# Attention and a 4096-step scan: pairs outermost with K streamed, three key tiles between turns to V, sums totalled by DMA, and the scan's u stacked on SiLU's result

## The chip, the cores and the metric

The kernel runs on one core of one Trainium2 chip. The metric is the device time of one execution in microseconds (us). The kernel before takes 2481.6 us, the median of three runs (2481.53 to 2481.61).

## The reference, cut to what matters

`x` is 4096 x 512, `ctx` 3202 x 512; there are 8 heads of 64, and all data is fp32.

```python
x = layernorm(builder_state, g1, beta1); base_n = layernorm(base_state, g1, beta1)
x = residual + mha(x, base_n, W_qkv, b_qkv, W_o, b_o)   # 8 heads, softmax over 3202 keys
xn = layernorm(x, g2, beta2)
U = (xn @ W_in.T + b_in) @ Bmat                         # 4096 x 64
def step(s, u_t):
    s = silu(s @ A.T) + u_t
    return (s, s)
states = scan(step, 0, U)                               # 4096 steps
x = residual + states @ Cmat + (program_probs.mean(1) @ W_prog.T + b_prog)
```

## The kernel before, in words

The program is written out by hand for each engine, and semaphores tie the engines together. It has four parts.

**Projections** (to about 330 us of the profile): Q, K and V are made in groups of 256 rows. An fp32 value is held as a high and a low part (F32R), so that a product needs three cheap passes. Q goes to DRAM (`q_scratch`); K (`kk`, both parts, all four head pairs) and V (`v`) stay in SBUF.

**Attention** (about 330 to 2240 us): 32 units, `u` = a block of 512 queries times a pair of heads, pairs innermost. Keys are 26 tiles of 128. For each key tile `scores` makes eight matmuls in four pairs, the two heads side by side on 64 rows each: high by high (L1068), low by high (L1070), high by low (L1072), and the negated row maximum (L1074). ScalarE takes the exponential (`exp_tile`, L535) of both heads' banks into a slot of `pt`; banks alternate between even and odd tiles, so the scores of tile t wait until the exponential of t - 2 is done. `pv` multiplies the slot with V in full fp32 (L1084), on tiles of 128 rows by 64 columns. One round `j` of the loop is two tiles: scores of 2j and 2j + 1, then `pv` of the two tiles before.

The row maxima of the next unit are made in the same rounds: `maxima` (L982, two matmuls; L987, four short ones, for the last 130 keys) writes banks 4 and 5, `take_max` on VectorE (L699, L702) reduces them, and each maxima product waits for the reduction of the one before (`max_taken`). There are 26 of them in a unit: in each round one ahead of the scores (`M_BEFORE`), one behind them (`M_AFTER`), and number 24 in the middle of round 9 (`M_MID`). `turn_max` (L996) transposes the result once a unit.

The softmax's sums are added tile by tile outside TensorE: 19 tiles by GpSimd into `accp` (L402), 7 by an accumulating DMA into `acc1` (`D_TILES`, L414). `total` on VectorE (L771) adds the two, `spread_sum` (L1094) spreads the sums over the partitions, `invert` and `scale_o` on VectorE divide, and the result goes to DRAM in two parts.

**Output projection, second layernorm and U** (to about 2393 us): `project` (L1142), `turn2`, `finish` (L1160), `take_u`.

**Scan** (about 2393 to 2444 us): the 4096 steps are cut into 256 chains of 16. A first pass starts all chains at zero, a second starts each with the end of its neighbour; a check then compares the ends, and a sequential loop is there for the case that they differ too much. A step is a matmul by A (L1190, in two halves of 128 chains), SiLU on ScalarE (L603) and the addition of u on VectorE (L872, L883), each waiting for the one before. Then the states are multiplied with Cmat and the rows are stored (to 2481 us).

The order of TensorE's work in a round is this code:

```python
for m in M_BEFORE[j]: maxima(u + 1, m, M_ORDER.index(m))
scores(u, 2 * j)
for m in M_MID[j]: maxima(u + 1, m, M_ORDER.index(m))
scores(u, 2 * j + 1)
for m in M_AFTER[j]: maxima(u + 1, m, M_ORDER.index(m))
pv(u, 2 * j - 2)
pv(u, 2 * j - 1)
```

## Time and profile before

| | |
|---|---|
| median of 3 runs | 2481.6 us |
| the profiled execution's own time | 2483.46 us |
| its span, first to last instruction | 2481.4 us |
| TensorE busy | 2396.4 us, 97% |
| GpSimd busy | 1703.1 us, 69% |
| VectorE busy | 1503.1 us, 61% |
| ScalarE busy | 1102.3 us, 44% |
| mean granted TensorE clock | 0.977 |

PE is TensorE's matmuls, PEld its weight loads, DVE VectorE, ACT ScalarE, POOL GpSimd, SP the engine that issues most DMAs. A matmul's record reaches from its start to its modelled end, and matmuls overlap, so steps are best read from one start to the next. "[0.38 <-DVE mx_part L699]" behind a row says that the engine was idle for 0.38 us ahead of it and what ended that. `x2` means that two records stand in one row.

### The profile page before, as it was taken

The numbers are of one execution on the slowest core, as the hardware profiler recorded it, in microseconds if no ns is written. First come the engines' busy times: TensorE is split into PE (matmuls) and PEld (weight loads), VectorE is DVE, ScalarE is ACT, GpSimd is POOL, SyncE is SP. The second block draws the span as 40 slices with busy tenths as digits, with TensorE's granted clock in tenths as the row PEclk, the third lists the DMA queues.
The fourth block names the chain that finished last, engine by engine and source line by source line (L and its number), as shares of the span: only waits on it lengthen the run. The fifth ranks groups of instructions, "written<-read, shape, count | busy, mean of one in ns | idle before, by whom it ended". The sixth has DMA issues, their size and how long they took to land.

```text
span 2481.4 us, 36866 instructions
## 1 busy us (share of the span) xinstructions
PE 2396.4 (97%) x14960; PEld 1404.0 (57%) x14960; DVE 1503.1 (61%) x2022; ACT 1102.3 (44%) x1383; POOL 1703.1 (69%) x943
## 2 busy tenths in 40 slices
PE   7999989999999999999999999999999999998986
PEld 7998855555555555555555555555555555545754
DVE  5765446666666666666666666666666666626645
ACT  3654334444444444444444444444444444442333
POOL 1200058888888888888888888888888888883301
PEclk9999999999999999999999999999999999999976
DMA  6640023333333333333333333333333333345513
GB/s 223 208 154 9 1 52 71 83 77 80 82 77 80 89 87 77 77 77 77 85 77 77 85 78 84 78 85 78 84 78 80 83 77 85 79 107 191 186 44 136
DMA packets 102347, 225.71 MB, mean 91 GB/s; under 512 B 7585, under 2 KB 40481, under 8 KB 101538
## 3 DMA queue, kind: packets, MB, share of 16 engines
q0 software_dynamic: 32256, 117.45, 23.8%
q1 hardware_dynamic: 69922, 105.91, 12.5%
q8 instruction: 118, 1.93, 0.3%
q14 instruction: 51, 0.42, 0.1%
HBM read 63.95 MB, written 41.94 MB: 43 GB/s over the span
## 4 chain that ended last, share of the span: by engine, by line
PE 89%; DVE 4%; DMA 3%; issue 2%; ACT 1%; POOL 1%; SPq 0%; ACTq 0%; DVEq 0%; POOLq 0%
PE ps L1084 30%; PE ps L982 10%; PE ps L1068 7%; PE ps L1072 7%; PE ps L1074 7%; PE ps L1070 7%; PE ps L948 4%; PE ps L1142 3%; PE ps L966 3%; PE ps L956 3%; DMA sums<-sums 2%; DVE mx_part L699 2%; PE ps L1160 1%; PE ps L930 1%; PE ps L1094 1%
## 5 line engine op out<-in xcount | busy, mean ns | idle before, releaser
L402 POOL TENSOR_TENSOR sums<-sums 128x1024 f32<-128x1024 f32 x576 | 1407.6, 2444 | 98.7 <-ACT sums L535 52.6
L699 DVE TENSOR_REDUCE mx_part<-ps 128x2 f32<-128x1024 f32 x768 | 941.1, 1225 | 669.7 <-PE ps L982 669.7
L535 ACT ACTIVATE sums<-ps 128x1024 f32<-128x1024 f32 x800 | 790.8, 1024 | 1027.0 <-PE ps L1074 904.9
L1084 PE MATMUL ps<-sums,v 128*64 128x512 f32 x3328 | 806.1, 605 | 0.0
L1084 PEld LDWEIGHTS ps<-sums,v 128*64 128x64 f32 x3328 | 201.8, 136 | 378.8 <-issue 273.3
L982 PE MATMUL ps<-kk,qh 64*128 64x512 f32 x1536 | 349.8, 450 | 4.9 <-DVE mx_part L699 4.4
L1068 PE MATMUL ps<-qh,kk 64*128 64x512 f32 x1664 | 334.7, 398 | 5.3 <-ACT sums L535 5.0
L982 PEld LDWEIGHTS ps<-kk,qh 64*128 64x128 f32 x1536 | 144.0, 184 | 334.2 <-DVE mx_part L699 260.2
L1072 PE MATMUL ps<-ql,kk 64*128 64x512 f32 x1664 | 329.2, 392 | 0.0
L1070 PE MATMUL ps<-qh,kk 64*128 64x512 f32 x1664 | 328.8, 391 | 0.0
L1074 PE MATMUL ps<-sh,ones_row 64*128 64x512 f32 x1664 | 327.9, 389 | 0.0
L414 POOL DMA_DIRECT2D sums<-sums x192 | 167.8, 874 | 23.8 <-ACT sums L535 20.2
L1068 PEld LDWEIGHTS ps<-qh,kk 64*128 64x128 f32 x1664 | 157.5, 186 | 36.9 <-ACT sums L535 14.0
L1072 PEld LDWEIGHTS ps<-ql,kk 64*128 64x128 f32 x1664 | 157.5, 185 | 35.7
L1074 PEld LDWEIGHTS ps<-sh,ones_row 64*128 64x128 f32 x1664 | 156.9, 185 | 35.9
L1070 PEld LDWEIGHTS ps<-qh,kk 64*128 64x128 f32 x1664 | 157.6, 185 | 32.8
L399 POOL COPY sums<-sums 128x1024 f32<-128x1024 f32 x32 | 33.2, 1037 | 166.5 <-DVE sums L771 145.9
L391 POOL MEMSET sh<- 128x512 f32 x2 | 1.0, 530 | 187.2 <-PE ps L966 187.2
L777 DVE RECIPROCAL ps<-ps 128x128 f32<-128x128 f32 x128 | 121.4, 953 | 10.2 <-PE ps L1094 10.2
L1142 PE MATMUL ps<-wo_hl,og 128*128 128x512 f32 x384 | 98.4, 407 | 4.2 <-DVE x L839 4.2
L435 POOL TENSOR_TENSOR xb<-xb,bo 128x512 f32<-128x512 f32 x32 | 40.3, 1283 | 85.2 <-DMA xb<-x 85.2
L771 DVE TENSOR_REDUCE sums<-sums 128x512 f32<-128x1024 f32 x64 | 79.6, 1246 | 17.4 <-DMA sums<-sums 17.4
(147 smaller groups left out, 1819.5 us busy)
## 6 DMA issues: line engine op xcount, KB each, us to landing
sums<-sums POOLq DMA_DIRECT2D x224, 512.0 KB, 4.6
q_scratch<-kk SPq DMA_DIRECT2D x32, 512.0 KB, 4.0
o_scratch<-ost SPq DMA_DIRECT2D x32, 512.0 KB, 2.9
og<-o_scratch SPq DMA_DIRECT2D x32, 512.0 KB, 4.6
xs<-x SPq DMA_DIRECT2D x16, 512.0 KB, 6.2
qh<-q_scratch SPq DMA_DIRECT2D x32, 256.0 KB, 6.5
ql<-q_scratch SPq DMA_DIRECT2D x32, 256.0 KB, 6.3
xb<-x SPq DMA_DIRECT2D x16, 512.0 KB, 5.8
```

The lines of the kernel that those rows point to most:

```text
L402: nc.gpsimd.tensor_tensor(accp[:, :], accp[:, :], pt[:, n % PT_SLOTS], ALU.add).then_inc(added_p, 1)
L414: nc.gpsimd.dma_start(acc1[:, :], pt[:, n % PT_SLOTS], accum_op=ALU.add).then_inc(added_d, 16)
L535: nc.scalar.activation(pt[:, n % PT_SLOTS], src, ACT.Exp, scale=SCALE).then_inc(exped, 1)
L699: nc.vector.tensor_reduce(mx_part[:, m % QT, :, m // QT], src, AX_X, ALU.max).then_inc(max_taken, 1)
L777: nc.vector.reciprocal(ps[:, 7, c], ps[:, 7, c]).then_inc(rden_ready, 1)
L982: ins = mm(ps[:, bank, :], q[r, (m % QT) * P:(m % QT + 1) * P], kk[r, p, 0, a:a + QB], start=True, stop=True)
L1068: mm(ps[:, b + h, :], kk[r, p, 0, key], qh[u % 3][r, :], start=True, stop=False)
L1070: mm(ps[:, b + h, :], kk[r, p, 1, key], qh[u % 3][r, :], start=False, stop=False)
L1072: mm(ps[:, b + h, :], kk[r, p, 0, key], ql[u % 2][r, :], start=False, stop=False)
L1074: ins = mm(ps[:, b + h, :], ones_row[r, :], sh[u % 2][r, :], start=False, stop=True)
L1084: ins = mm(ps[HD * h:HD * (h + 1), 6, :], v[:, t, f:f + HD], pt[:, n % PT_SLOTS, h * QB:(h + 1) * QB], start=(t == 0), stop=(t == NT - 1))
L1142: ins = mm(ps[:, 2 + t, :], og[:, d % 2, a, k, rows], wo_hl[:, b, k], start=(i == 0), stop=(i == len(PASSES) - 1))
```

## The change

- Units run with the head pair outermost (`unit`), pairs in the order 2, 3, 0, 1. Only two pairs of K stay in SBUF: the pairs 0 and 1 are stored to DRAM while they are made (`store_k`, 26 DMAs) and loaded back (`load_k`, 8 DMAs) into the slots of pairs 2 and 3 when those are done with.
- The room goes to seven `pt` slots instead of four, and to two accumulators each for GpSimd and for the DMA.
- The 26 key tiles are worked in `BATCHES` of 2, 3, 3, ... 3: nine blocks of the product with V in a unit, where there were thirteen. Three maxima products stand in a batch: one ahead, one in the middle of the second tile, one behind the third. The product with the maxima's row (now `score_shift`) is a part of its own, and `turn_max` stands at the start of a unit.
- 9 tiles of a unit are added by DMA, 17 by GpSimd; `total` is gone, and one more accumulating DMA (`send_sum`) adds GpSimd's sum to the DMA's.
- The scan keeps v = SiLU's result, and u under it on the other 64 partitions, and multiplies both at once with A stacked twice: A(v + u). VectorE adds u only for the states of the second pass, behind the chain. There are 31 steps instead of 32. `take_u` copies u twice. The check sums one product instead of two.

```diff
-M_BEFORE = [[2 * j] for j in range(NJ - 1)] + [[25]]
-M_MID = [[24] if j == 9 else [] for j in range(NJ)]
-M_AFTER = [[2 * j + 1] for j in range(NJ - 1)] + [[]]
-M_ORDER = [m for j in range(NJ) for m in M_BEFORE[j] + M_MID[j] + M_AFTER[j]]
-
-D_TILES = [4, 8, 11, 14, 17, 20, 23]
+BATCHES = [(0, 2)] + [(3 * i - 1, 3 * i + 2) for i in range(1, 9)]
+
+PAIR_ORDER = [2, 3, 0, 1]
+K_PARTS = 4
+
+D_TILES = [2, 5, 8, 11, 13, 16, 19, 21, 24]
 P_TILES = [t for t in range(NT) if t not in D_TILES]
-PT_SLOTS = 4
+PT_SLOTS = 7
...
+def unit(w):
+
+    return w % BLOCKS, PAIR_ORDER[w // BLOCKS]
+
+
+def k_slot(w):
+
+    return PAIRS - 2 + w // BLOCKS % 2
...
+            def store_k(g):
+                for p in (0, 1):
+                    sp.wait_ge(k_ready, FC * g + (p + 1))
+                    keys = slice(g * GW, (g + 1) * GW)
+                    sp.dma_start(k_scratch[p][:, :, keys], kk[:, p, :, keys].bitcast(F32)).then_inc(k_stored, 16)
+
+            def load_k(pi, part):
+                sp.wait_ge(k_stored, 32 * C_G)
+                keys = slice(part * KPAD // K_PARTS, (part + 1) * KPAD // K_PARTS)
+                sp.dma_start(kk[:, pi, :, keys].bitcast(F32), k_scratch[PAIR_ORDER[pi]][:, :, keys]).then_inc(k_loaded, 16)
...
-                    nc.gpsimd.tensor_tensor(accp[:, :], accp[:, :], pt[:, n % PT_SLOTS], ALU.add).then_inc(added_p, 1)
+                    nc.gpsimd.tensor_tensor(acc[:, :], acc[:, :], pt[n % PT_SLOTS][:, :], ALU.add).then_inc(added_p, 1)
...
+            def send_sum(u):
+
+                pool.wait_ge(added_p, len(P_TILES) * (u + 1))
+                pool.wait_ge(added_d[u % 2], 16 * ((len(D_TILES) + 1) * (u // 2 + 1) - 1))
+                nc.gpsimd.dma_start(accd[u % 2][:, :], accp[u % 2][:, :], accum_op=ALU.add).then_inc(added_d[u % 2], 16)
...
-            for k in range(2 * LCH):
+            for k in range(2 * LCH - 1):
+                if k == 2 * LCH - 2:
+                    act.wait_ge(cmp_step, 1)
                 for h, c in scan_halves():
                     act.wait_ge(z_done, 2 * k + (h + 1))
-                    nc.scalar.activation(sg[:, c], ps[SD:2 * SD, h, 0:NCH // 2], ACT.Silu).then_inc(silu_done, 1)
+                    out_ = v_next[:, 0, c] if k == LCH - 1 else v_steps[:, (k + 1) % LCH, c]
+                    nc.scalar.activation(out_, ps[0:SD, h, 0:NCH // 2], ACT.Silu).then_inc(silu_done, 1)
...
-            def total(u, h):
-                dve.wait_ge(added_d, 16 * len(D_TILES) * (u + 1))
-                dve.wait_ge(added_p, len(P_TILES) * (u + 1))
-                nc.vector.tensor_reduce(acc0[:, h * QB:(h + 1) * QB], half(sums[:, PT_SLOTS + 1:], h), AX_X, ALU.add)\
-                    .then_inc(summed, 1)
...
-            for h, c in scan_halves():
-                nc.vector.memset(st[:, 0, c], 0.0).then_inc(st_ready, 1)
-
+            nc.vector.memset(v_steps[:, 0, :], 0.0).then_inc(st_ready, 1)
+
+            dve.wait_ge(silu_done, 2 * (LCH - 1))
+            nc.vector.tensor_copy(end1, v_steps[:, LCH - 1, :]).then_inc(cmp_step, 1)
...
+                dve.wait_ge(silu_done, 2 * (LCH + k))
+                nc.vector.tensor_tensor(s_steps[:, k, :], v_steps[:, k, :], u_steps[:, k, :], ALU.add).then_inc(st_ready, 1)
...
+            rows = (slice(0, HD), slice(HD, 2 * HD))
+
+            def score_half(u, t, second):
+
+                n, p = NT * u + t, k_slot(u)
+                if not second:
+                    if t == 0:
+                        pe.wait_ge(qh_loaded[u % 3], 16 * (u // 3 + 1))
+                        pe.wait_ge(ql_loaded[u % 2], 16 * (u // 2 + 1))
+                    wait(pe, exped, n - 1)
+                b, key = 2 * (t % 2), slice(t * P, (t + 1) * P)
+                for h, r in enumerate(rows):
+                    if second:
+                        mm(ps[:, b + h, :], kk[r, p, 0, key], ql[u % 2][r, :], start=False, stop=False)
+                    else:
+                        mm(ps[:, b + h, :], kk[r, p, 0, key], qh[u % 3][r, :], start=True, stop=False)
+                if not second:
+                    for h, r in enumerate(rows):
+                        mm(ps[:, b + h, :], kk[r, p, 1, key], qh[u % 3][r, :], start=False, stop=False)
+
+            def score_shift(u, t):
+
+                b = 2 * (t % 2)
                 if t == 0:
                     pe.wait_ge(shift_ready, u + 1)
-                    pe.wait_ge(qh_loaded[u % 3], 16 * (u // 3 + 1))
-                    pe.wait_ge(ql_loaded[u % 2], 16 * (u // 2 + 1))
...
-                for j in range(NJ):
+                for i, (a, z) in enumerate(BATCHES):
+                    if i == 0:
+                        if u > 0:
+                            turn_max(u)
+                        for t in (0, 1):
+                            score_half(u, t, False)
+                            score_half(u, t, True)
+                            if t == 0 and ahead:
+                                maxima(u + 1, 0)
+                        for t in (0, 1):
+                            score_shift(u, t)
+                        if ahead:
+                            maxima(u + 1, 1)
+                        if u > 0:
+                            pv(u - 1, NT - 1)
+                        continue
+                    last = i == len(BATCHES) - 1
                     if ahead:
-                        for m in M_BEFORE[j]:
-                            maxima(u + 1, m, M_ORDER.index(m))
-                    scores(u, 2 * j)
-                    if ahead:
-                        for m in M_MID[j]:
-                            maxima(u + 1, m, M_ORDER.index(m))
-                    scores(u, 2 * j + 1)
-                    if ahead:
-                        for m in M_AFTER[j]:
-                            maxima(u + 1, m, M_ORDER.index(m))
-                        if j == NJ - 1:
-                            turn_max(u + 1)
-                    if j > 0:
-                        pv(u, 2 * j - 2)
-                        pv(u, 2 * j - 1)
-                    elif u > 0:
-                        pv(u - 1, NT - 2)
-                        pv(u - 1, NT - 1)
-                    if j == 2 and u > 0:
+                        maxima(u + 1, a)
+                    for t in range(a, z):
+                        score_half(u, t, False)
+                        if ahead and t == a + 1:
+                            maxima(u + 1, a + 1)
+                        if ahead and last and t == a + 2:
+                            maxima(u + 1, a + 2)
+                        score_half(u, t, True)
+                        score_shift(u, t)
+                    if ahead and not last:
+                        maxima(u + 1, a + 2)
+                    for t in range(0 if i == 1 else a - 1, z - 1):
+                        pv(u, t)
+                    if i == 2 and u > 0:
                         spread_sum(u - 1)
...
-            for k in range(2 * LCH):
+            pe.wait_ge(u_ready, X_G)
+            pe.wait_ge(st_ready, 1)
+            for k in range(2 * LCH - 1):
                 for h, c in scan_halves():
-                    pe.wait_ge(st_ready, 2 * k + (h + 1 if k < LCH else h + 3))
-                    states = st[:, k % 2, c] if k < LCH else s_from[:, k - LCH, c]
-                    mm(ps[:, h, 0:NCH // 2], at_sb[:, :], states, start=True, stop=True).then_inc(z_done, 1)
-            pe.wait_ge(cmp_step, 3)
-            for k in (0, 1):
-                ins = mm(ps[0:1, 2 + k, 0:NCH], ones[0:SD, 0:1], sq[:, k], start=True, stop=True)
-            ins.then_inc(sums_done, 1)
+                    wait(pe, silu_done, 2 * (k - 1) + (h + 1))
+                    mm(ps[0:SD, h, 0:NCH // 2], at_sb[:, :], uv_steps[:, k % LCH, c], start=True, stop=True)\
+                        .then_inc(z_done, 1)
```

TensorE in the middle of a unit. Names: `kk` is K, `qh`, `ql` the high and low part of Q, `sh` the row of maxima, `sums` before and `pt` after hold the exponentials. Before, from the scores of a round's second tile on:

```order
L1068 MATMUL ps<-qh_64,kk 128x512 [waits exped]
L1068 MATMUL ps<-qh_64,kk 128x512
L1070 MATMUL ps<-qh_64,kk 128x512 x2
L1072 MATMUL ps<-ql_68,kk 128x512 x2
L1074 MATMUL ps<-sh_70,ones_row 128x512 x2
L982 MATMUL ps<-kk,qh_65 128x512 [waits max_taken]
L982 MATMUL ps<-kk,qh_65 128x512
L1084 MATMUL ps<-sums,v 64x512 [waits exped]
L1084 MATMUL ps<-sums,v 64x512
L1084 MATMUL ps<-sums,v 64x512 [waits exped]
L1084 MATMUL ps<-sums,v 64x512
L982 MATMUL ps<-kk,qh_65 128x512 [waits max_taken]
```

After, from the middle of a batch's second tile on (L987 is `maxima`, L1076, L1079 and L1074 the score pairs, L1087 the row of maxima):

```order
L1079 MATMUL ps<-qh_66,kk 128x512 x2
L987 MATMUL ps<-kk,qh_64 128x512 [waits max_taken]
L987 MATMUL ps<-kk,qh_64 128x512
L1074 MATMUL ps<-ql_67,kk 128x512 x2
L1087 MATMUL ps<-sh_69,ones_row 128x512 x2
L1076 MATMUL ps<-qh_66,kk 128x512 [waits exped]
L1076 MATMUL ps<-qh_66,kk 128x512
L1079 MATMUL ps<-qh_66,kk 128x512 x2
L1074 MATMUL ps<-ql_67,kk 128x512 x2
L1087 MATMUL ps<-sh_69,ones_row 128x512 x2
L987 MATMUL ps<-kk,qh_64 128x512 [waits max_taken]
L987 MATMUL ps<-kk,qh_64 128x512
```

Before, two maxima products have eight pairs or a V block between them. Now the second and third of a batch have six pairs between them, and so have the first and second.

TensorE where one unit ends and the next begins. Before (L996 is `turn_max`, L1084 `pv`):

```order
L1074 MATMUL ps<-sh_69,ones_row 128x512 x2
L996 MATMUL ps<-ident,mxp 65x128 [waits o_scaled,max_ready]
L996 MATMUL ps<-ident,mxp 65x128 x3
L1084 MATMUL ps<-sums,v 64x512 [waits exped]
L1084 MATMUL ps<-sums,v 64x512
L1084 MATMUL ps<-sums,v 64x512 [waits exped]
L1084 MATMUL ps<-sums,v 64x512
L982 MATMUL ps<-kk,qh_65 128x512 [waits qh_loaded_1,max_taken]
L982 MATMUL ps<-kk,qh_65 128x512
```

After, the end of the first batch of a unit (L1097 is `pv`):

```order
L1074 MATMUL ps<-ql_68,kk 128x512 x2
L1087 MATMUL ps<-sh_70,ones_row 128x512 [waits shift_ready]
L1087 MATMUL ps<-sh_70,ones_row 128x512 x3
L987 MATMUL ps<-kk,qh_65 128x512 [waits max_taken]
L987 MATMUL ps<-kk,qh_65 128x512
L1097 MATMUL ps<-pt_71,v 64x512 [waits exped]
L1097 MATMUL ps<-pt_71,v 64x512
L987 MATMUL ps<-kk,qh_65 128x512 [waits max_taken]
L987 MATMUL ps<-kk,qh_65 128x512
```

The transposes have gone ahead of the unit's first scores, and the unit's second and third maxima products have only one tile of V between them.

VectorE in the scan, before (L872 and L883 are the additions of the two passes, L887 to L892 belong to the check):

```order
L867 MEMSET work 64x128 [waits u_ready]
L867 MEMSET work 64x128
L872 TENSOR_TENSOR work<-work,su 64x128 [waits silu_done] x32
L875 COPY work<-work 64x256 [waits st_ready]
L876 MEMSET su 64x1
L879 COPY su<-work 64x127
L879 COPY su<-work 64x128
L883 TENSOR_TENSOR su<-work,su 64x128 [waits silu_done] x32
L887 TENSOR_TENSOR work<-su,work 64x256 [waits st_ready]
L889 TENSOR_TENSOR work<-work 64x256 [waits cmp_step]
L890 TENSOR_TENSOR work<-su 64x256
L892 COPY work<-ps 1x256 [waits sums_done]
```

After (L892 is the addition for the states, L894 to L906 the check):

```order
L886 MEMSET su 64x256 [waits u_ready]
L889 COPY work<-su 64x256 [waits silu_done]
L892 TENSOR_TENSOR s_all<-su,u_high 64x256 [waits silu_done] x16
L894 TENSOR_TENSOR work<-su,work 64x256
L897 TENSOR_TENSOR work<-s_all 64x256 [waits st_ready]
L899 TENSOR_TENSOR work<-work 64x256 [waits cmp_step]
L901 SCALAR_TENSOR_TENSOR work<-work 64x256 [waits cmp_step]
L904 TENSOR_REDUCE flag_f<-ps 1x1 [waits sums_done]
L906 TENSOR_SCALAR flag<-flag_f 1x1 [waits cmp_step]
```

The additions of the first pass and the copies between the passes are gone; those of the second pass now write a tensor that the scan doesn't read.

## Rows read from the trace of the kernel before

**Rows 1.** The page, part 4: the chain that ended last, by engine, whole span.
```profile
PE 89%; DVE 4%; DMA 3%; issue 2%; ACT 1%; POOL 1%; SPq 0%; ACTq 0%; DVEq 0%; POOLq 0%
```

**Rows 2.** The windows: busy us (x instructions) by engine, PEclk, DMA share, GB/s.
```profile
190.00:300.00 110.00, 110.00 (x693) 95.44 (x693) 59.09 (x143) 45.26 (x82) 0.00 (x0) 1.00 0.02 6
480.00:2200.00 1720.00, 1703.13 (x10864) 879.18 (x10862) 1067.23 (x976) 787.09 (x840) 1470.15 (x783) 1.00 0.37 81
2394.30:2418.80 24.50, 18.67 (x62) 13.97 (x61) 11.71 (x32) 8.74 (x33) 0.00 (x0) 0.50 0.00 1
```

**Rows 3.** The timeline of TensorE, one round: start us, us, line, xcount.
```profile
1003.71 0.50 PE L982 MATMUL ps<-kk,qh 64*128 64x512 f32 x2
1004.05 0.40 PE L1068 MATMUL ps<-qh,kk 64*128 64x512 f32 x2
...
1005.88 0.41 PE L982 MATMUL ps<-kk,qh 64*128 64x512 f32 x2
1006.22 1.94 PE L1084 MATMUL ps<-sums,v 128*64 128x512 f32 x8
1008.09 0.50 PE L982 MATMUL ps<-kk,qh 64*128 64x512 f32 x2
```

**Rows 4.** The chain of waits: two spreads of sums, one unit apart.
```profile
1057.66 0.86 PE ps L1094 x4
...
1116.79 0.86 PE ps L1094 x4
```

**Rows 5.** The timeline of all engines around the extra maximum of round 9.
```profile
1025.59 0.51 PE L982 MATMUL ps<-kk,qh 64*128 64x512 f32 x2
...
1026.14 1.23 DVE L699 TENSOR_REDUCE mx_part<-ps 128x2 f32<-128x1024 f32 x1 [1.08 <-PE ps L982]
...
1026.64 0.40 PE L1074 MATMUL ps<-sh,ones_row 64*128 64x512 f32 x2
1027.08 1.02 ACT L535 ACTIVATE sums<-ps 128x1024 f32<-128x1024 f32 x1 [2.44 <-PE ps L1074]
1027.42 0.30 PEld L987 LDWEIGHTS ps<-kk,qh 64*128 64x128 f32 x4 [0.82 <-DVE mx_part L699]
1027.42 0.44 PE L987 MATMUL ps<-kk,qh 64*128 64x130 f32 x4 [0.38 <-DVE mx_part L699]
```

**Rows 6.** The timeline of TensorE at the end of a unit: turn of the maxima.
```profile
1042.01 0.65 PE L996 MATMUL ps<-ident,mxp 128*65 128x128 f32 x4
```

**Rows 7.** The timeline of TensorE in the last unit: two round starts.
```profile
2203.57 0.50 PE L1068 MATMUL ps<-qh,kk 64*128 64x512 f32 x2
...
2207.48 0.50 PE L1068 MATMUL ps<-qh,kk 64*128 64x512 f32 x2
```

**Rows 8.** DMA issues: size and median us from issue to landing.
```profile
sums<-sums POOLq DMA_DIRECT2D x224, 512.0 KB, 4.6
```

**Rows 9.** The timeline of all engines behind the last exponential.
```profile
2228.95 1.11 ACT L532 ACTIVATE sums<-ps,small 128x1024 f32<-128x1024 f32 x1
...
2229.83 5.41 POOL L402 TENSOR_TENSOR sums<-sums 128x1024 f32<-128x1024 f32 x2
...
2238.72 0.30 PEld L1094 LDWEIGHTS ps<-sums,ones 128*64 128x64 f32 x4 [7.11 <-DVE sums L771]
```

**Rows 10.** The timeline of all engines, one step of the scan.
```profile
2396.62 0.93 PEld L1190 LDWEIGHTS ps<-work,at_sb 64*128 64x128 f32 x4 [0.63 <-DVE work L872]
...
2397.46 0.27 ACT L603 ACTIVATE work<-ps 64x128 f32<-64x128 f32 x1 [0.86 <-PE ps L1190]
2397.76 0.80 DVE L872 TENSOR_TENSOR work<-work,su 64x128 f32<-64x128 f32 x2 [0.76 <-ACT work L603]
...
2398.19 1.22 PE L1190 MATMUL ps<-work,at_sb 64*128 64x128 f32 x4 [0.34 <-DVE work L872]
```

**Rows 11.** The chain of waits behind the scan: start us, us, what.
```profile
2444.05 0.28 ACT work L603
...
2446.34 1.88 PE ps L1193 x4
```

303 lines of the change are left out of this document (138 added, 165 removed).

## The prediction

> **What bounds the kernel now.** I read the chain of waits first: TensorE holds 89% of it [rows 1]. The stage windows then say where the time lies and at which clock: the attention loop is nearly the whole span, TensorE is busy 1703 of 1720 us there at granted clock 1.00, and only the scan runs at the lower level, 0.50, 1.2 GHz [rows 2]. So the loop is priced by the order of TensorE's instructions, and the scan by its latencies.
>
> One round of the loop handles two key tiles. From one first maxima product (L982) to the next it takes 1008.09 - 1003.71 = 4.38 us [rows 3]. The steps inside are starts of matmul pairs. Inside a run of score and maxima pairs the step is 1.83/8 = 0.23 (L1068 at 1004.05 to L982 at 1005.88). Two tiles of the product with V take 1.87 (1006.22 to 1008.09), and the two steps at the borders, 0.34 behind the turn back (1003.71 to 1004.05) and 0.34 into V (1005.88 to 1006.22), are 0.11 too long each. Ten pair steps at 0.23 and eight V matmul records in four steps of 0.43 would be 4.03, so what I call a turn, out to V and back, costs **0.34 us**. Thirteen rounds, a spread of sums and a turn of the maxima make a unit (one head pair by 512 queries) of 1116.79 - 1057.66 = 59.13 us [rows 4].
>
> The loop has one regular wait of TensorE. All maxima products write the same two banks, so each waits until VectorE has reduced the one before. At the extra maximum in round 9 the product starts at 1025.59, VectorE at 1026.14 for 1.23, and the next maxima product at 1027.42 [rows 5]. **From start to start two maxima products can't be closer than 1.83 us.** The last score pair began at 1026.64, so without the wait the product would have started at 1026.87: 0.55 late. The whole round is 1.0 us long where four short pairs need 0.28, so this wait costs about 0.75 a unit. In all other rounds the two maxima stand 2.2 us apart (1003.71 to 1005.88 and on to 1008.09, [rows 3]): no wait.
>
> **The change, part by part.**
>
> *Fewer turns.* Nine V blocks a unit for thirteen: -4 x 0.34 = -1.36 us. The extra maximum of round 9 is gone as such: -0.75. Number and kind of matmuls stay. A unit without any wait would be 59.13 - 1.36 - 0.75 = 57.0 us.
>
> *Three maxima in a stretch without V.* A three-tile batch is maximum M1, four pairs, two pairs, M2, two pairs, four pairs, M3, then V. Unhindered, M2 would start 0.34 + 6 x 0.23 = 1.72 behind M1 and M3 at 0.34 + 13 x 0.23 = 3.33. By the 1.83 rule they start at 1.83 and 3.66. V follows at 0.34 unhindered, but a matmul whose weight load had to wait is not overlapped with the one ahead: in [rows 5] load and matmul of the late one start together. I add 0.1 for that, so V comes 3.66 + 0.43 - 3.33 - 0.34 = **0.42 us** late. Without the 0.1 it is 0.32, my lower bound. That is more than a batch gains: half a turn, 0.17 against one and a half old rounds. Whole batch: 3.66 + 0.43 + V of three tiles (1.87 + 2 x 0.43 = 2.73) = 6.82, against 1.5 x 4.38 = 6.57 before. Seven batches: 7 x 0.42 = 2.94 us. The last batch has two tail maxima, whose reduction is short; only its second maximum is late: 0.2.
>
> *Start of a unit.* The first maximum and the second are six steps apart, 6 x 0.23 = 1.38: 0.45 late. Then one tile of V lies between the second and the third, 0.43 + 1.0 = 1.43: 0.4 late. Together 0.83. The turn of the maxima moves from ahead of V to behind it; its block of four short matmuls (0.65 at 1042.01, [rows 6]) stays at that.
>
> *The third tile's scores* reuse the banks of the first, so they wait for its exponential. The last pair of a tile starts at 1026.64, ScalarE at 1027.08 for 1.02 us [rows 5]: released 1.5 us behind that last pair. In a batch that is 1.03 + 1.5 = 2.53; TensorE, already held by M2, would load there at 2.4. Cost 0.03 at most, taken as nothing since M3's release covers it. In the last unit no maxima hold TensorE, and this wait shows bare: a round of two tiles is 2207.48 - 2203.57 = 3.91 there [rows 7], the load would go at 1.7 and goes at 2.3, about 0.46 net in each of eight batches, 3.7 against 1.4 gained by the turns: **+2.3**.
>
> *Sum of a unit:* 2.94 + 0.2 + 0.83 - 1.36 - 0.75 = **+1.86 us, for 31 units +57.7**. Bounds by the same rows: without the 0.1 at any late load it is 7 x 0.32 + 0.1 + 0.65 - 2.11 = +0.9 (+27); with 0.2 at each of the nine (the load's own 0.3 in [rows 5] would be the most) it is +2.8 (+86).
>
> *Totals by DMA.* Each unit loses two VectorE reductions and gains an accumulating DMA; landing takes 4.6 us [rows 8]. Inside the loop it must land before the second V block behind, some 15 us: hidden. GpSimd gets 17 additions for 19 and seven buffers for four, so it waits less; it isn't in the chain. At the end it is bare. Before, the last additions begin at 2229.83 for 5.41, VectorE's totals follow, and the spread starts at 2238.72, 8.7 behind 2230, where the last exponential ends [rows 9]. Now the DMA of tile 24 goes off about 0.6 behind that exponential and lands at 5.2, the one addition left (2.7) is done by then, and the sum's own DMA lands 4.6 and its issue later, about 10.4 behind 2230: **+1.7** (between -1 and +4).
>
> *K streamed.* 26 stores and 8 loads on SP's queue. The stores are queued between loads of x in the projections, where the DMA engines are 2% busy from 190 to 300 us [rows 2]; each waits for keys that are done a group earlier than the slot of x it is queued ahead of. The loads have eight units each. Nothing; if that cover were gone it is one or two landings, under 10 us. The fourth exponential waits for the last store, issued near 322 and needed near 340: nothing.
>
> *Scan.* From TensorE's start to ScalarE's is 0.84 (2396.62 to 2397.46), to VectorE's 0.30 more (2397.76), to TensorE's next start 0.43 (2398.19): 1.56 us [rows 10], 32 times. The stacked product takes VectorE out; ScalarE's result releases TensorE some 0.02 later than it did VectorE: 0.84 + 0.32 = **1.16**, 31 times. TensorE's own work in a step, 0.93 of weight loads for both halves, still fits. Before, the first SiLU starts at 2397.46 - 2 x 1.56 = 2394.34 and the last ends at 2444.33 [rows 10, 11]; now the first starts 0.5 later (a second copy of u ahead of the table load) and the last ends at 2394.8 + 30 x 1.16 + 0.7 = 2430.3: -14.0. The check behind it loses half of the 1.88 us of its product [rows 11] and two of three small steps, and gains two of the same length: -1.4. **-15.4** (between -9, if ScalarE's scattered write costs double, and -17).
>
> *Sum:* 57.7 + 2.3 + 1.7 - 15.4 = **+46.3 us**. The profiled execution took 2483.46 (span 2481.4), the median run 2481.6, 0.1% less; I put the sum on the median: **2528 us**.
>
> **The rivals.** (A) The forecast, 2528; own range 2497 to 2552.
>
> (B) The late weight load costs nothing. If a maxima product's weights are loaded while the wait lasts, M2 and M3 are late only by VectorE's time, and each gap shrinks by 0.11: 0.21 a batch, 1.5 + 0.1 + 0.6 for a unit, +0.2 with the gains, so +7 + 2 + 2 - 15 = -4: 2478. Against it: in [rows 5] the load of the product that waits starts when the wait ends, 1027.42, and not in the 0.5 us before. The Trainium skill, "TensorE: Matmul & The Clock Gate" (The mechanism, Part 3), says that TensorE pulls weight loads ahead of matmuls in flight when their row group is free; by that rule, taken to hold for a load that waits for a semaphore too, the time would be 2478 and not 2528. Here the trace does not agree: the load at 1027.42 came with its matmul.
>
> (C) The other side: faster. One mechanism: VectorE's release comes earlier in the new order than in round 9. At a chain of 1.72 instead of 1.83 a unit's gain and loss are about +0.35 and the scan's 15 us pay for it; at 1.6 no maximum waits, a unit is 2.1 shorter, and the time is 2481.6 - 65 + 4 - 15 = 2405. For it speaks only that there is one place to read the chain from; against it that VectorE's 1.23 alone is two thirds of it.
>
> (D) Worse: exponentials are held up by buffers. A unit now has ten accumulating DMAs in a row, each waiting for the one before; where two lie two tiles apart, 4.4 us, they are closer than a landing of 4.6 [rows 8] and its issue. Seven buffers cover some 15 us, so I expect nothing; one microsecond a unit would be 2559.
>
> **How the numbers follow.** (A) 0.74, (B) 0.09, (C) 0.07, (D) 0.10. The likeliest gives 2528. The range takes (A)'s upper end and comes down a little below its lower one, towards (B), and leaves two in ten outside: 2490 to 2552. Within 0.2% (about what a measurement of this kernel can tell from no change, 2476.6 to 2486.6) lies the larger part of (B): 0.06. Faster: (C) and the rest of (B), 0.09. Slower: 0.85.
>
> **What would show it.** In the loop: waits of the maxima products for VectorE at two places in every batch, each pair of starts 1.83 apart, a batch of 6.8 us, a unit of 61.0; nine V blocks and TensorE's busy share down although its work is the same. Scan steps of 1.16 and ScalarE released by TensorE alone. The spread of the last sums about 10 us behind the last exponential. Wrong would be: a batch under 6.57 (then the maxima didn't wait, C or B), a unit over 62 with ScalarE waiting for DMA (D), a scan step over 1.3.

## The result, and the profile after

| | time, us | range of the runs |
|---|---|---|
| before, beside it | 2481.6 | 2481.5 to 2483.4 (4) |
| changed | **2524.0** | 2523.3 to 2524.9 (4) |

The ratio is 1.0169, with a 95% interval of 1.0152 to 1.0187: the change made the kernel slower by 42.4 us. Forecast were 46.3 and 2528, and the time lies in the range. The profiled execution of the changed kernel took 2523.8 us, its span is 2521.9, against 2481.4 before.

The page of the changed kernel, the chain that ended last, by engine, and the windows of the two stages that bear on it (columns as in [rows 2]):

```profile
PE 92%; DVE 4%; issue 1%; ACT 1%; POOL 1%; DMA 1%; POOLq 0%; SPq 0%; ACTq 0%; DVEq 0%
```

```profile
190.00:300.00 110.00, 110.00 (x698) 95.69 (x697) 57.84 (x140) 44.59 (x81) 0.00 (x0) 1.00 0.13 44
480.00:2200.00 1720.00, 1706.18 (x10618) 841.84 (x10616) 995.53 (x905) 783.59 (x819) 1367.39 (x791) 1.00 0.50 108
```

Beside [rows 1, 2]: TensorE has more of the chain, and in 1720 us of the loop it gets through 10,618 matmul records where it got through 10,864. The clock is the same, 1.00. The busy share is no guide here: it rose from 1703 to 1706 us, although TensorE does the same work more slowly. The record of a pair that comes late or behind V is longer (0.50 for 0.39), so a part of such waits counts as work. The stores of K show from 190 to 300 us (DMA share 0.13, before 0.02), where TensorE is busy throughout as before.

The timeline of TensorE, one batch of three tiles, and then its weight loads and VectorE in the same batch (columns as in [rows 5]):

```profile
1026.87 0.50 PE L987 MATMUL ps<-kk,qh 64*128 64x512 f32 x2
...
1028.36 0.40 PE L1079 MATMUL ps<-qh,kk 64*128 64x512 f32 x2
1028.70 0.50 PE L987 MATMUL ps<-kk,qh 64*128 64x512 f32 x2
...
1030.21 0.39 PE L1087 MATMUL ps<-sh,ones_row 64*128 64x512 f32 x2
1030.53 0.49 PE L987 MATMUL ps<-kk,qh 64*128 64x512 f32 x2
1030.95 2.80 PE L1097 MATMUL ps<-pt,v 128*64 128x512 f32 x12
1033.68 0.50 PE L987 MATMUL ps<-kk,qh 64*128 64x512 f32 x2
```

```profile
1028.69 0.19 PEld L987 LDWEIGHTS ps<-kk,qh 64*128 64x128 f32 x2 [0.37 <-DVE mx_part L748]
...
1029.42 0.19 PEld L1076 LDWEIGHTS ps<-qh,kk 64*128 64x128 f32 x2 [0.19 <-ACT pt L579]
...
1030.53 0.19 PEld L987 LDWEIGHTS ps<-kk,qh 64*128 64x128 f32 x2 [0.35 <-DVE mx_part L748]
```

```profile
1027.42 1.23 DVE L748 TENSOR_REDUCE mx_part<-ps 128x2 f32<-128x1024 f32 x1 [1.06 <-PE ps L987]
1029.24 1.23 DVE L748 TENSOR_REDUCE mx_part<-ps 128x2 f32<-128x1024 f32 x1 [0.60 <-PE ps L987]
1031.06 1.23 DVE L748 TENSOR_REDUCE mx_part<-ps 128x2 f32<-128x1024 f32 x1 [0.59 <-PE ps L987]
```

This is the batch that the forecast described: the three maxima at 1026.87, 1028.70 and 1030.53, 1.83 apart both times, V at 0.42 behind the third (forecast 0.43), the next batch at 1033.68. A batch takes 6.81 us (forecast 6.82). The loop of waits is all there: product 1026.87, VectorE 1027.42 to 1028.65, product 1028.70. VectorE stands idle 0.6 us in each turn of it, since it waits for the product just as the product waits for it.

At a unit's start the first three maxima stand as follows, in the timeline of TensorE:

```profile
1001.20 0.40 PE L987 MATMUL ps<-kk,qh 64*128 64x512 f32 x2
...
1002.92 0.50 PE L987 MATMUL ps<-kk,qh 64*128 64x512 f32 x2 [0.18 <-DVE mx_part L748]
1003.36 1.08 PE L1097 MATMUL ps<-pt,v 128*64 128x512 f32 x4
1004.75 0.50 PE L987 MATMUL ps<-kk,qh 64*128 64x512 f32 x2 [0.32 <-DVE mx_part L748]
```

The second and the third are 1.83 apart, but the first and the second 1.72. The first follows a score pair here, not a V block, and its record is 0.40 and not 0.50; VectorE starts 0.44 behind it instead of 0.55:

```profile
1001.64 1.23 DVE L748 TENSOR_REDUCE mx_part<-ps 128x2 f32<-128x1024 f32 x1 [3.99 <-PE ps L987]
```

So 1.83 is the distance behind a product that itself came late or behind V, as all three of a batch do; behind one that ran on in the stream it is 1.72, once in a unit.

And two spreads of sums in the chain of waits, which answer to [rows 4]:

```profile
1019.28 0.86 PE ps L1107 x4
1080.22 0.86 PE ps L1107 x4
```

A unit takes 60.94 us here (59.13 before). Measured from the end of one unit's last exponential to that of the next, 30 units of the changed kernel lie between 60.89 and 60.94. Before, the units were not so even: seven of 31 were 59.9 to 61.5 us long instead of 59.13, the last one longest.

The scan, the timeline of all engines in two of its steps, which answers to [rows 10]:

```profile
2451.29 0.71 PEld L1214 LDWEIGHTS ps<-su,at_sb 128*64 128x64 f32 x4 [0.44 <-ACT su L651]
2452.02 0.80 ACT L651 ACTIVATE su<-ps 64x128 f32<-64x128 f32 x2 [0.35 <-PE ps L1214]
2452.44 0.71 PEld L1214 LDWEIGHTS ps<-su,at_sb 128*64 128x64 f32 x4 [0.44 <-ACT su L651]
```

From load to load it is 2452.44 - 2451.29 = 1.15 us, forecast 1.16, before 1.56. The way there is another: from TensorE to ScalarE 0.73 instead of 0.84, but ScalarE's own result, written with a stride of 16 columns, takes 0.42 until TensorE can start, not 0.32.

The end of the loop, the timeline of all engines behind the last exponential (to be held against [rows 9]):

```profile
2272.16 0.88 POOL L449 DMA_DIRECT2D accd<-pt  x1 [1.84 <-DMA accd<-pt]
...
2272.77 2.69 POOL L438 TENSOR_TENSOR accp<-accp,pt 128x1024 f32<-128x1024 f32 x1
...
2273.97 1.12 ACT L576 ACTIVATE pt<-ps,small 128x1024 f32<-128x1024 f32 x1
2275.10 1.57 POOL L459 TENSOR_TENSOR ost<-oraw,ost 128x512 fp32r<-128x512 f32 x1
2276.33 2.64 POOL L438 TENSOR_TENSOR accp<-accp,pt 128x1024 f32<-128x1024 f32 x1
...
2278.62 1.19 POOL L449 DMA_DIRECT2D accd<-pt  x1
...
2285.55 0.88 POOL L455 DMA_DIRECT2D accd<-accp  x1 [3.38 <-DMA accd<-pt]
2293.49 1.98 PE L1107 MATMUL ps<-accd,ones 128*64 128x512 f32 x4 [16.01 <-DMA accd<-accp]
```

The last exponential ends at 2275.09 and the spread starts at 2293.49, 18.4 us later; 8.7 before, forecast 10.4. Here the trace leaves the path of the forecast.

**Where the 40.5 us between the two spans lie.** The exponential that closes the first unit ends 0.5 earlier than before. Then 30 units at 60.92 instead of 59.13 make +53.7; the uneven units of before had cost it 5.1 beyond 59.13 each, which is gone; the last unit takes 58.4 where it took 61.5, -3.1. Behind the last exponential +9.7, and from the last spread to the end -14.2. Sum +40.5.

### The profile page after: what moved, and what is told of

The parts are those of the page before. It is cut to its first block, busy times and chain, and to the rows that moved or that the text cites. A ratio compares the mean times of both kernels' runs of the same rounds, so it can differ in the third digit from the quotient of the medians.

```text
span 2521.9 us, 36752 instructions
## 1 busy us (share of the span) xinstructions
PE 2440.6 (97%) x14954; PEld 1372.4 (54%) x14954; DVE 1426.9 (57%) x1904; ACT 1131.6 (45%) x1397; POOL 1628.6 (65%) x975
## 3 DMA queue, kind: packets, MB, share of 16 engines
q1 hardware_dynamic: 79170, 119.54, 14.4%
## 4 chain that ended last, share of the span: by engine, by line
PE 92%; DVE 4%; issue 1%; ACT 1%; POOL 1%; DMA 1%; POOLq 0%; SPq 0%; ACTq 0%; DVEq 0%
PE ps L1097 28%; PE ps L987 13%; PE ps L1076 8%; PE ps L1074 7%; PE ps L1079 7%; PE ps L1087 7%; PE ps L951 4%; PE ps L1165 3%; DVE mx_part L748 3%; PE ps L969 3%; PE ps L959 3%; PE ps L1214 1%; PE ps L1183 1%; PE ps L933 1%; PE ps L1107 1%
## 5 line engine op out<-in xcount | busy, mean ns | idle before, releaser
L438 POOL TENSOR_TENSOR accp<-accp,pt 128x1024 f32<-128x1024 f32 x512 | 1266.9, 2474 | 118.0 <-ACT pt L579 88.6
L579 ACT ACTIVATE pt<-ps 128x1024 f32<-128x1024 f32 x800 | 801.3, 1025 | 982.0 <-PE ps L1087 957.8
L1097 PE MATMUL ps<-pt,v 128*64 128x512 f32 x3328 | 777.4, 601 | 0.0
L1097 PEld LDWEIGHTS ps<-pt,v 128*64 128x64 f32 x3328 | 213.3, 136 | 386.0 <-issue 307.3
L987 PE MATMUL ps<-kk,qh 64*128 64x512 f32 x1536 | 380.1, 492 | 19.2 <-DVE mx_part L748 19.2
L987 PEld LDWEIGHTS ps<-kk,qh 64*128 64x128 f32 x1536 | 143.2, 183 | 393.5 <-DVE mx_part L748 212.9
L1076 PE MATMUL ps<-qh,kk 64*128 64x512 f32 x1664 | 339.7, 404 | 1.6 <-ACT pt L579 1.6
L1074 PE MATMUL ps<-ql,kk 64*128 64x512 f32 x1664 | 332.2, 395 | 0.0
L449 POOL DMA_DIRECT2D accd<-pt x256 | 230.5, 900 | 152.8 <-ACT pt L579 88.8
L1079 PE MATMUL ps<-qh,kk 64*128 64x512 f32 x1664 | 328.2, 391 | 0.0
L1087 PE MATMUL ps<-sh,ones_row 64*128 64x512 f32 x1664 | 322.7, 390 | 0.0
L1076 PEld LDWEIGHTS ps<-qh,kk 64*128 64x128 f32 x1664 | 156.4, 184 | 78.6 <-ACT pt L579 54.4
L1087 PEld LDWEIGHTS ps<-sh,ones_row 64*128 64x128 f32 x1664 | 157.2, 185 | 33.6
L1074 PEld LDWEIGHTS ps<-ql,kk 64*128 64x128 f32 x1664 | 157.1, 185 | 24.3
L1079 PEld LDWEIGHTS ps<-qh,kk 64*128 64x128 f32 x1664 | 157.2, 185 | 22.2
L455 POOL DMA_DIRECT2D accd<-accp x32 | 28.1, 878 | 130.8 <-DMA accd<-pt 130.8
L1165 PEld LDWEIGHTS ps<-wo_hl,og 128*128 128x128 f32 x384 | 73.5, 198 | 26.5 <-issue 11.8
```

Of the source, the lines that this page charges most:

```text
L438: nc.gpsimd.tensor_tensor(acc[:, :], acc[:, :], pt[n % PT_SLOTS][:, :], ALU.add).then_inc(added_p, 1)
L449: nc.gpsimd.dma_start(acc[:, :], pt[n % PT_SLOTS][:, :], accum_op=ALU.add).then_inc(added_d[u % 2], 16)
L579: nc.scalar.activation(pt[n % PT_SLOTS][:, :], src, ACT.Exp, scale=SCALE).then_inc(exped, 1)
L987: ins = mm(ps[:, bank, :], q[r, (m % QT) * P:(m % QT + 1) * P], kk[r, p, 0, a:a + QB], start=True, stop=True)
L1074: mm(ps[:, b + h, :], kk[r, p, 0, key], ql[u % 2][r, :], start=False, stop=False)
L1076: mm(ps[:, b + h, :], kk[r, p, 0, key], qh[u % 3][r, :], start=True, stop=False)
```

## The experiments

The kernel before stood beside them on the same chip each time, at 2479.5 to 2482.8 us. The runs with both halves and the one with two maxima a round and the last sum on VectorE were made on a second chip, the one without K loads on a third; a difference in time between runs on different chips is sure to some 3 us only. A quiet unit is one of the many of a run that agree within 0.25 us.

| run | time, us | ratio to before, 95% | quiet unit, us | last exponential to last spread, us |
|---|---|---|---|---|
| before | 2481.6 | | 59.13 | 8.7 |
| changed | 2524.0 | 1.0152 to 1.0187 | 60.92 | 18.4 |
| changed, maxima read half | 2459.3 | 0.9891 to 0.9926 | 58.90 | 19.1 |
| before, maxima read half | 2460.4 | 0.9893 to 0.9929 | 58.60 | 8.7 |
| changed, old order of tiles | 2469.7 | 0.9928 to 0.9964 | 59.10 | 21.0 |
| before, new scan | 2465.2 | 0.9913 to 0.9949 | 59.13 | 8.7 |
| changed, two tiles, two maxima a round | 2444.1 | 0.9829 to 0.9859 | 58.30 | 20.6 |
| changed, last sum on VectorE | 2518.4 | 1.0129 to 1.0160 | 60.93 | 11.3 |
| changed, four buffers | 2546.9 | 1.0250 to 1.0278 | 60.93 | 15.0 |
| **before, new scan, two maxima a round** | **2434.9** | 0.9797 to 0.9827 | 58.28 | 8.7 |
| changed, maxima and exponentials half | 2416.7 | 0.9718 to 0.9750 | 56.82 | 21.3 |
| changed, two maxima a round, both half | 2440.9 | 0.9825 to 0.9858 | 58.30 | 20.9 |
| changed, two maxima a round, last sum on VectorE | 2439.1 | 0.9806 to 0.9840 | 58.30 | 13.4 |
| changed, four buffers, no K loads | 2527.5 | 1.0174 to 1.0208 | 60.92 | 14.9 |

### Is it VectorE's reduction that sets the batch?

The changed kernel, but the reduction of a maxima product reads only the first 256 of each head's 512 columns, so the maxima are of half the keys:

```diff
-nc.vector.tensor_reduce(mx_part[:, m % QT, :, m // QT], src, AX_X, ALU.max).then_inc(max_taken, 1)
+nc.vector.tensor_reduce(mx_part[:, m % QT, :, m // QT], src[:, :, 0:QB // 2], AX_X, ALU.max).then_inc(max_taken, 1)
```

> The changed kernel, in which VectorE reduces only the first half of the keys of each full maxima product (256 of 512 columns per head), so the softmax shift is a maximum over about half the keys. Everything else stays. Theory (VectorE's release of the maxima banks sets the batch): the reduction falls from 1.23 to about 0.7 us, two maxima products may then stand 1.3 us apart, less than the 1.38 of the closest pair, and none waits. A batch loses 0.42 and a unit 3.9 us; but the third tile's scores then come at 2.18 behind the batch's start while the first tile's exponential is released at 2.53, so about 0.23 a batch is given back. Unit 59 us, time about 2462. Rival (the loss is in the new layout, the K slots, or more DMA traffic that slows matmuls): the unit stays at 60.9 and the time at 2524.

Measured: 2459.3 us, 64.7 us less, with no other edit. The timeline of TensorE in one batch of that kernel:

```profile
1001.35 0.49 PE L987 MATMUL ps<-kk,qh 64*128 64x512 f32 x2
...
1003.08 0.39 PE L987 MATMUL ps<-kk,qh 64*128 64x512 f32 x2
...
1003.54 0.40 PE L1087 MATMUL ps<-sh,ones_row 64*128 64x512 f32 x2
1003.90 0.49 PE L1076 MATMUL ps<-qh,kk 64*128 64x512 f32 x2
...
1004.93 0.39 PE L987 MATMUL ps<-kk,qh 64*128 64x512 f32 x2
1005.24 2.79 PE L1097 MATMUL ps<-pt,v 128*64 128x512 f32 x12
1007.97 0.50 PE L987 MATMUL ps<-kk,qh 64*128 64x512 f32 x2
```

No maximum waits for VectorE: they are 1.73 and 1.85 apart. But the batch is 6.62, not 6.40 (one and a half rounds less half a turn): the third tile's scores start 0.36 behind the pair ahead instead of 0.23 (1003.54 to 1003.90). What held them, its weight load says:

```profile
1003.89 0.18 PEld L1076 LDWEIGHTS ps<-qh,kk 64*128 64x128 f32 x2 [0.40 <-ACT pt L579]
```

The pair behind this late one starts 0.33 and not 0.23 later (1004.23), so 0.13 of waiting costs 0.23, nearly all that the batch is too long. A second limit lies just below the first: the exponential of the batch's first tile. The same edit in the kernel before shows that there only the one late product of round 9 was at stake:

```diff
-nc.vector.tensor_reduce(mx_part[:, m % QT, :, m // QT], src, AX_X, ALU.max).then_inc(max_taken, 1)
+nc.vector.tensor_reduce(mx_part[:, m % QT, :, m // QT], src[:, :, 0:QB // 2], AX_X, ALU.max).then_inc(max_taken, 1)
```

> The kernel before with the same halved reduction. Theory: only maximum 24 in round 9 waits, about 0.75 us a unit, so the unit goes from 59.13 to 58.4 and the time from 2481.6 to about 2458. Rival (VectorE's share of work slows others in general): a gain like that of the changed kernel, 60 us or more. If both kernels are at about 2460 then, the turns saved and the exponential's wait cancel.

Measured: 2460.4 us, a unit 0.53 shorter. So with VectorE out of the way the new order is 0.3 us a unit behind the old one (58.9 and 58.6), and with it 1.8. Four turns fewer should have put it ahead; where they went the runs with both halves show, below.

### The order of the tiles alone, and the scan alone

First the changed kernel (its K, its buffers, its totals, its scan) with the old order of rounds, maxima and turn:

```diff
-BATCHES = [(0, 2)] + [(3 * i - 1, 3 * i + 2) for i in range(1, 9)]
+M_BEFORE = [[2 * j] for j in range(NJ - 1)] + [[25]]
+M_MID = [[24] if j == 9 else [] for j in range(NJ)]
+M_AFTER = [[2 * j + 1] for j in range(NJ - 1)] + [[]]
```

> The changed kernel with TensorE's and VectorE's old order in the attention loop (two tiles a round, maxima where they were, turn of the maxima at the end of a unit); K streamed, sums by DMA, seven buffers and the new scan stay. Theory (order of the maxima is the whole loss): unit 59.13 again, without the irregular units of the kernel before; 30 x 1.8 = 54 us less than 2524, about 2469, so 12 under the kernel before. Rival (K streaming, more accumulating DMAs or the pair order cost something in the loop): more than 2481.6 minus 15 for the scan plus 10 for the end, that is above 2480.

Measured: 2469.7 us. The order of the tiles costs 2524.0 - 2469.7 = 54.3 us, all of the loss and more. Then the kernel before with nothing but the new scan (its main line):

```diff
-nc.vector.tensor_tensor(st[:, 1 - k % 2, c], sg[:, c], u_steps[:, k, c], ALU.add)
...
+mm(ps[0:SD, h, 0:NCH // 2], at_sb[:, :], uv_steps[:, k % LCH, c], start=True, stop=True)
```

> The kernel before with the new scan alone (u stacked on SiLU's result, 31 steps, shorter check). Theory: step 1.16 instead of 1.56, 15.3 us less, 2466. Rival (the scan's gain depends on the rest, for instance its clock): less than 10 us gained.

Measured: 2465.2 us, 17 less (by the interval 13 to 22). The scan keeps its worth wherever it stands. In its trace the span is 15.7 us shorter, and 14.4 of that lie behind the last spread. Together the two runs also say what streamed K, seven buffers and totals by DMA do in the old order: 2469.7 with them, 2465.2 without. That is no gain, but the traces show two effects that cancel: with them the last exponential ends 12.1 us sooner (2216.6 for 2228.7; no uneven units, and a last unit of 56.0 for 60.2), and from there to the last spread it takes 21.0 instead of 8.7.

### Two tiles a round, and the maxima spread evenly

The reading so far says: maxima in threes are the fault, and round 9 of the kernel before had it too. The changed kernel with two maxima in each of 13 rounds, and the turn of the maxima at the next unit's start, as the change has it:

```diff
-for i, (a, z) in enumerate(BATCHES):
+for j in range(NT // 2):
+    if j == 0 and u > 0:
+        turn_max(u)
...
+        maxima(u + 1, 2 * j)
...
+        maxima(u + 1, 2 * j + 1)
```

> The changed kernel with rounds of two key tiles again, but with exactly two maxima in each of the 13 rounds of a unit and the turn of the maxima at the start of the next unit, as the changed kernel has it. Theory (VectorE's release of the maxima's banks sets the length wherever three maxima stand in a row): with no third maxima in a round nothing waits for VectorE, a round takes the 4.38 us of before, a unit about 58.4 us (60.9 in the changed kernel, 59.1 in the two-tile order that has one round with three maxima), the whole 2524 - 31 x 2.5 = about 2446 us. Rival (the turn of the maxima at the unit's start costs as much as the third maxima of round 9 did): a unit stays at 59.1 us and the whole at about 2469. Second rival (the turns between the kinds of matmuls weigh more than the trace showed, since there are 13 a unit again instead of 9): above 2470.

Measured: 2444.1 us, the unit 58.30, as the theory had it (two units, 11 and 19, take 60.1). Both rivals are out. The timeline of TensorE shows two round starts without a wait:

```profile
1003.92 0.50 PE L991 MATMUL ps<-kk,qh 64*128 64x512 f32 x2
...
1008.29 0.50 PE L991 MATMUL ps<-kk,qh 64*128 64x512 f32 x2
```

Now the same order in the kernel before (with the new scan), without K streamed, with four buffers and VectorE's totals:

```diff
-M_BEFORE = [[2 * j] for j in range(NJ - 1)] + [[25]]
-M_MID = [[24] if j == 9 else [] for j in range(NJ)]
-M_AFTER = [[2 * j + 1] for j in range(NJ - 1)] + [[]]
+M_BEFORE = [[2 * j] for j in range(NJ)]
+M_AFTER = [[2 * j + 1] for j in range(NJ)]
...
+                    if j == 0 and u > 0:
+                        turn_max(u)
```

> The kernel before with the new scan, and with its rounds of two tiles put in the order of two maxima in each of 13 rounds and the turn of the maxima at the start of the unit: no K streamed, four buffers, sums totalled by VectorE as before. Theory (the order of the maxima alone does it): units of about 58.4 us save for the irregular ones of before (about 59.2 to 59.5), the whole 2465.2 - 31 x 0.73 = about 2443 us, within 5 us of the changed kernel in the same order; then streaming K, seven buffers and totals by DMA are worth next to nothing. Rival (VectorE's two totals in the first two rounds of a unit, 1 us each, delay the maxima there once the turn stands in the same place): units stay at 59 us or more and the whole at 2460 or above, and the new totals by DMA have a worth of about 15 us in this order.

Measured: 2434.9 us, better than expected and **the best of all**, 46.7 us under the kernel before. Its units are 58.28, and only three are longer by 0.05 to 1.2. The rival fell: VectorE's two totals delay nothing. My sum had left the uneven units of before in; in this order they are gone, with four buffers. The end of its loop, the timeline of VectorE and TensorE:

```profile
2198.98 2.35 DVE L775 TENSOR_REDUCE sums<-sums 128x512 f32<-128x1024 f32 x2
...
2201.38 1.98 PE L1085 MATMUL ps<-sums,ones 128*64 128x512 f32 x4 [6.23 <-DVE sums L775]
```

That is 8.7 behind the last exponential, where the changed kernel in the same order needs 20.6. The other parts of the change are a loss of about 9 us here, and this tail is more than all of it (its last unit, 56.2 for 59.3, gives some back).

### The tail

The changed kernel, but in the last unit VectorE adds GpSimd's sum to the DMA's:

```diff
-                send_sum(u)
+                if u < UNITS - 1:
+                    send_sum(u)
...
+            nc.vector.tensor_tensor(accd[u % 2][:, :], accd[u % 2][:, :], accp[u % 2][:, :], ALU.add)
```

> The changed kernel, but in the last unit alone GpSimd's sum is added to the DMA's sum by one VectorE addition instead of by the last accumulating DMA. Theory (the sum by DMA stands on the path once, behind the last exponential, where it took 7.9 us, from 2285.55 to 2293.49 us): a VectorE addition of 128x1024 takes 1 to 1.5 us, so the time falls by about 6.6 us, to about 2517. Rival (GpSimd and the DMA of tile 24 are the late ones, and with the vector addition the remaining parts just wait for them or the tail is bound elsewhere, by the loads of the output projection): no more than 2 us less, 2522 to 2524.

Measured: 2518.4 us, 5.7 less; the spread comes 11.3 behind the last exponential, 7.1 earlier. The timeline of VectorE and TensorE:

```profile
2285.86 1.23 DVE L854 TENSOR_TENSOR accd<-accd,accp 128x1024 f32<-128x1024 f32 x1 [0.58 <-DMA accd<-pt]
2287.14 1.98 PE L1114 MATMUL ps<-accd,ones 128*64 128x512 f32 x4 [8.90 <-DVE accd L854]
```

VectorE waits for the DMA of tile 24, still 2.6 later than all of the old tail. Whether the two edits add, a further run asks (the even order of two tiles with this addition):

```diff
+                for j in range(NT // 2):
...
+                if u < UNITS - 1:
+                    send_sum(u)
```

> The changed kernel with rounds of two tiles, two maxima in each round and, for the last unit only, the VectorE addition in place of the sum by DMA. Theory (the two edits lie apart and add): 2444.1 - 5.7 = about 2438.4 us; the kernel before with the new scan and the same order (2434.9) stays ahead by about 3.5, since its last tile goes to GpSimd and not to a DMA. Rival (the last unit is shorter in this order, 56.2 us, so GpSimd and the DMA chain are the later ones and the edit gains less): 2441 to 2444.

Measured: 2439.1 us, 5.0 less than without the addition, near the 2438.4 of the sum. In its trace the spread comes 13.4 behind the last exponential instead of 20.6. The times alone don't prove it, since the intervals of the two ratios touch (0.9806 to 0.9840, and 0.9829 to 0.9859). Nor are they apart from that of the kernel before in the same order (0.9797 to 0.9827), so which of the two is faster by now stays open.

### The buffers and the K loads

```diff
-PT_SLOTS = 7
+PT_SLOTS = 4
```

> The changed kernel with four buffers for the exponentials instead of seven. Theory (in batches of three tiles ScalarE has time in hand, and the buffers take away only the irregular waits of about a microsecond in some units, for GpSimd and the accumulating DMA): between 2524 and 2534, likeliest about 2527, and units that are no longer all equal. Rival (the seven buffers are needed in every batch, since three exponentials wait for products that stand behind three tiles of scores): ScalarE waits in each batch, TensorE with it, units longer by over 3 us, the whole above 2600. If the time stays within 2 us of 2524, the buffers bought nothing in this order, and the evenness of the units is the batches' doing.

Measured: 2546.9 us, 22.9 more, between my two cases: the quiet units stay at 60.93, but units 8 to 11 and 16 to 19 take 62.2 to 64.9, 17.9 us in sum, and the last unit 65.7 instead of 58.4; the spread then comes 3.4 sooner behind it. Those eight units are the ones in which K of the next pair is loaded. The timeline of SyncE's queue and of GpSimd at the start of unit 8:

```profile
817.03 0.59 SPq L307 DMA_DIRECT2D kk<-k_scratch  x1
```

```profile
827.85 0.88 POOL L455 DMA_DIRECT2D accd<-accp  x1 [7.09 <-DMA accd<-pt]
```

GpSimd waits 7.09 us there for the accumulating DMA of tile 24, against 3.1 to 3.8 in the four units before. Just before, in the timelines of ScalarE and TensorE, an exponential waits for an accumulating DMA to free its buffer, and scores that need its banks wait for it:

```profile
827.42 1.94 ACT L577 ACTIVATE pt<-ps 128x1024 f32<-128x1024 f32 x2 [3.67 <-DMA accd<-pt]
```

```profile
828.50 0.50 PE L1076 MATMUL ps<-qh,kk 64*128 64x512 f32 x2 [2.29 <-ACT pt L577]
```

Cause or chance: the same kernel without the eight loads (the third and fourth pair are computed with the K of the first two) tells.

```diff
-                if 2 <= pi < PAIRS and part < K_PARTS:
-                    load_k(pi, part)
```

> The changed kernel with four buffers for the exponentials and without the eight transfers that bring K of the third and fourth pair back from memory (so those two pairs are computed with the K of the first two). With the transfers this kernel took 2546.9 us, and its units 8 to 11 and 16 to 19, in whose first microseconds the transfers stand, took 61.9 to 64.9 us in place of 60.93, in sum 17.9 us more. Theory (the transfer holds up the accumulating DMAs beside it, they hold a buffer, and with four buffers ScalarE and then TensorE wait): all those units take 60.9 us, the time falls by about 18 us to about 2529. Rival (those units are longer for another reason that falls on the same units, the granted clock or the pair's place in memory): the time stays at 2543 to 2547.

Measured: 2527.5 us, 19.5 less (18 by the ratios). Units 8 to 11 and 16 to 19 take 60.9 to 61.0; the same place in the timeline of GpSimd:

```profile
822.29 0.88 POOL L453 DMA_DIRECT2D accd<-accp  x1 [3.66 <-DMA accd<-pt]
```

So a K load slows the accumulating DMAs beside it, and with four buffers that reaches TensorE. What is left against seven buffers, 2527.5 to 2524.0, is the last unit, 7.7 longer, less a tail that is 3.5 shorter. In the changed kernel the same delay is there, a unit without and one with a load in the timeline of GpSimd,

```profile
762.13 0.88 POOL L455 DMA_DIRECT2D accd<-accp  x1 [3.73 <-DMA accd<-pt]
...
825.39 0.88 POOL L455 DMA_DIRECT2D accd<-accp  x1 [6.06 <-DMA accd<-pt]
```

and both units take 60.9: seven buffers swallow it. The Trainium skill, "DMA: Bandwidth & Descriptors" (Queues, rings and completion order), says that a DMA engine takes packets in turn from the queues that have work; with GpSimd's and SyncE's queues both busy an accumulate would land later, and the waits of 7.09 with the load and 3.66 without agree. The last unit stays long with four buffers even without K loads, 66.1 us: that is not K's doing. In the last unit of the first of these kernels TensorE waits once for an exponential, in its timeline:

```profile
2248.43 0.80 PE L1076 MATMUL ps<-qh,kk 64*128 64x512 f32 x2 [5.02 <-ACT pt L577]
```

After this idle stretch its granted clock is 0.50 from 2247.5 to 2253.5, the lower level (1.2 GHz): pairs step by 0.43 instead of 0.23, and V of four tiles takes 5.25 where it takes 3.65 at the full clock. So a wait of 5.0 us costs some 7.3.

### What the turns are worth

The changed kernel with maxima of half the columns, and exponentials of half of theirs too (128x512, save for the first seven tiles; the other half of a buffer keeps old values):

```diff
+                k = slice(0, 2 * QB if n < PT_SLOTS else QB)
+                src = src[:, k]
```

> The changed kernel, batches of three tiles, where the maxima read only half of their columns and the exponentials are taken of only half of theirs (128x512 instead of 128x1024, save for the first seven tiles), so that neither VectorE nor ScalarE can hold TensorE. Theory (a batch alone is 1.5 rounds less one half of the turns' price, 1.5 x 4.38 - 0.17 = 6.40 us; with the maxima halved it still took 6.62, because the third tile's scores wait for the first tile's exponential): a batch of 6.40 us, a unit of about 57.4 us against 58.9 with the maxima alone halved, the whole 2459.3 - 31 x 1.5 = about 2413 us. Rival (the turns that batches save are not worth 0.34 us each once the waits are gone): batch stays near 6.6, unit at 58.5 or above, the whole at 2447 or above.

> The same halved maxima and halved exponentials in the order with rounds of two tiles and two maxima in each of 13 rounds (the run before that one gave 2444.1 us with units of 58.30 us). Theory (nothing waits in this order even with whole maxima and whole exponentials): units stay at 58.3 us within 0.1, the time between 2438 and 2444. Against the batches of three with the same halving it then shows what four turns fewer are worth by themselves, by the theory 0.9 to 1.4 us a unit. Rival (two-tile rounds were also held, and halving helps both alike): units below 57.9.

The second run is the order with two maxima in each round, with the same halves. Measured: 2416.7 us and 2440.9 us; quiet units 56.82 and 58.30. Two batch starts of the first in the timeline of TensorE:

```profile
1000.01 0.49 PE L989 MATMUL ps<-kk,qh 64*128 64x512 f32 x2
...
1006.38 0.50 PE L989 MATMUL ps<-kk,qh 64*128 64x512 f32 x2
```

A batch of three is 6.37 us with nothing in its way. Four turns fewer are worth 58.30 - 56.82 = 1.48 us a unit, 0.37 each: the idea of the batches is sound. (Eight units of this kernel, numbers 11 and 13 to 19, are 0.4 to 5.4 us longer, TensorE waiting for exponentials there; the comparison goes by the quiet ones.) In the longest, unit 19, beside a K load, ScalarE waits for a buffer that an accumulating DMA holds:

```profile
1440.76 1.08 ACT L581 ACTIVATE pt<-ps 128x512 f32<-128x512 f32 x2 [8.49 <-DMA accd<-pt]
```

So seven buffers swallow a K load in units of 60.9 us and no longer in units of 56.8. That units 13 to 15, without K loads, are longer too is not explained. The two-tile order gains nothing from the halves in a unit: there whole maxima and whole exponentials were hidden.

So for one unit of 60.92 the runs give a ladder: 56.82 for the stream, 2.08 for the exponential of the first tile (58.90), 2.02 more for the maxima (60.92). The shares go by this order of the steps: whole maxima with half exponentials were not run. Even maxima in rounds of two give 58.30, below either limit.

## Why the prediction was right

**The bound and the batch: right.** Chain 1.83, the batch 6.81 for 6.82, V 0.42 behind the third maximum for 0.43, a unit 60.92 against 59.13 + 1.86 = 60.99. Only at a unit's start is the chain once 1.72, so the second maximum is 0.34 late there and not 0.45. Halving the reductions brings 2.02 us a unit back, and the old order brings back 54.3 us of the whole, so that the maxima in threes are the cause is shown, not only argued.

**The late weight load, rival (B): refuted.** The load at 1028.69 stands with its matmul at 1028.70, 0.33 behind the last pair's start; so do the ones at 1030.53. The rule of the Trainium skill ("TensorE: Matmul & The Clock Gate", The mechanism, Part 3), taken for loads that wait for a semaphore too, does not hold in this trace: loads that wait for nothing start 0.22 to 0.23 ahead of their matmuls (0.23 at 1027.21), the held ones only when the wait is over. What it would have given, 2478, was 46 us off.

**The price of a turn: right, a little low.** 0.37 measured for 0.34. The unit without any wait, 57.0 in the forecast, is 56.82.

**The exponential of the first tile: right in the sum, but not priced by itself.** I had "0.03 at most, taken as nothing since M3's release covers it". It is covered (the scores at 1029.51 follow at 0.23), but bare it is worth 2.08 us a unit: the edit that frees VectorE gets half of what it should. Whoever had gone on from my text would have expected 57 us and found 58.9.

**The loop's sum: 60.0 forecast, 45.0 measured.** "31 units" at +1.86 took all units of before as 59.13; it spent 5.1 us more than that in uneven units, which vanish. The first unit ends 0.5 earlier and not 1.9 later: its fifth exponential starts 3.5 sooner (339.24 for 342.76), and the rest takes 3.0 longer; why it starts sooner stays open. And the last unit, "+2.3", came out at -3.1. The +2.3 itself was right: in the changed kernel's last unit a batch takes 6.17 (2242.08 to 2248.25) against 1.5 x 3.91 = 5.87, eight times 0.30, and with the old order the changed kernel's last unit takes 56.0 for 58.4. Missed was that the last unit of before was no quiet one but took 61.5, its exponentials waiting for accumulating DMAs (5.57 us ahead of the one at 2177.63), TensorE with them, and then at a granted clock of 0.53 (2178.7 to 2182). With four buffers the changed kernel needs 65.7 there and with seven 58.4, so the buffers are worth 7.3 in that unit. I had costed them at nothing since GpSimd isn't in the chain; in the last unit the waits for buffers were.

**The tail: the one path that was wrong.** "The DMA of tile 24 goes off about 0.6 behind that exponential": it goes off 3.5 behind (2278.62), since GpSimd is in arrears with an addition, the low part of o and another addition ahead of it, all in one queue. "Lands at 5.2": it takes 6.93 until the sum's DMA is issued, and that one 7.94 to the spread, where I took the median of 4.6 over the whole kernel. Here four loads of 512 KB for the output's projection are issued beside them, at 2279.46; that they are what slows the landings is likely by what the K loads do, but no run leaves them out. 3.53 + 6.93 + 7.94 = 18.40 for 10.4. My bound of +4 was broken by 5.7. It is the same wrong use of a median as at K: a landing is a price for its surroundings.

**K streamed: right, but covered by something else.** It costs nothing in the changed kernel. I had named as cover the eight units that a load has, and as price "one or two landings, under 10 us". With four buffers that cover is still there and the loads cost 19.5 us, by a path that the forecast lacks: not K late for TensorE, but the accumulating DMAs beside it. The cover was the three added buffers.

**The scan: right.** The step is 1.15 for 1.16, from the last spread to the end 14.2 less where 15.4 was forecast, and alone in the kernel before 14.4 there, 17 by the times (13 to 22). Its parts, a shorter latency of TensorE's and a longer one of ScalarE's, were off by 0.1 each and cancel.

**(C) and (D).** In the batches VectorE's release was no earlier than in round 9: 1.83 again. The 1.72 of (C) occurs once a unit, at its start, and gains 0.1 there. Waits for buffers don't lengthen the loop of the changed kernel. With four buffers 23 us are lost, but by the K loads (17.9) and in the last unit (7.3, less 3.4 in the tail). (D)'s own cause, ten accumulating DMAs in a row, costs the middle of the loop nothing even then: without the K loads its units stay at 60.9.

Of the 46.3 forecast the loop, then, is 15 too high, the tail 8 too low and the scan 1.2 too low, which makes the 40.5 between the spans. The large errors have separate causes and opposite signs, so that the total is better than its parts is luck; the quiet unit, which carries the sign and most of the size, is not. The range's upper end doesn't follow from its terms either: +86 + 2.3 + 1.7 - 15.4 gives 2556, not 2552.

## What to carry to other kernels

Before work is grouped to save switches, count every producer's release inside the longer group: two maxima a round were free, three in a batch made the unit 2.6 us longer (60.92 for 58.30) in spite of fewer turns, and the exponential was next in line. Put operations that share one buffer at even distances first; here that alone, with the scan, gave 2434.9 us. And price whatever the last iteration exposes (a chain of DMAs, a queue in arrears) from its own surroundings, not from a median of the loop.

## What was not expected of the hardware

- A landing of 512 KB by accumulating DMA has a median of 4.5 us; the last two of the changed kernel took 6.4 and 7.9 us. At the start of the eight units with a K load of 832 KB, GpSimd waited 5.3 to 7.2 us for it in the changed kernel; with four buffers 5.7 to 7.1, and without the loads 2.0 to 3.7 at the same places.
- Of two nested limits the one on top hides the other: freeing VectorE gave 2.02 us a unit and freeing ScalarE after it 2.08, but in the batch shown of the changed kernel only 0.19 us of a weight load's idle time are put down to ScalarE.
- The distance of two products that share VectorE's banks is not one number: 1.83 us behind a product that came late or behind V, 1.72 behind one in the stream.
- A matmul pair that came late or behind V is recorded 0.1 longer (0.50 for 0.39), so the busy share rose while the work went more slowly.
